# The attention stage of a Hyena and mixture-of-experts layer, written out over its 240 steps in place of a loop

### Which function is being tuned?

```python
h = _layer_norm(x, ln1_g, ln1_b)
q = ((x @ wq + bq) * HEAD_DIM ** (-0.5)).reshape(b, s, N_HEADS, HEAD_DIM)
k = (x @ wk + bk).reshape(b, s, N_HEADS, HEAD_DIM)
v = (x @ wv + bv).reshape(b, s, N_HEADS, HEAD_DIM)
scores = jnp.einsum('bqhd,bkhd->bhqk', q, k)
p = jax.nn.softmax(scores, axis=-1)
o = jnp.einsum('bhqk,bkhd->bqhd', p, v).reshape(b, s, d)     # b = 1, s = 2048, 16 heads of 8
...                                                          # then wo, residual, experts
```

### What was edited?

The five loops become Python loops: the same 240 steps stand one behind the other in each engine's instruction stream, with constants where the pass number went in. No operation, tile, buffer or wait between engines is added or taken away, and the steps keep their order.

```diff
--- before.py
+++ after.py
@@ -1073,7 +1073,7 @@
             for dst, src in ho_loads:
                 sp.dma_start(dst, src).then_inc(ho_loaded, 16)
             neg_rows(0, 0)
-            with sp.Fori(0, loops - 1) as it:
+            for it in range(loops - 1):
                 for r in range(G):
                     head(it * G + r, r, True)
             for h in range((loops - 1) * G, NH - 1):
@@ -1111,7 +1111,7 @@
             for e in range(2):
                 pool.wait_ge(w_hi_ready, e + 1)
                 ew.pool_lo(pool, e)
-            with pool.Fori(0, loops - 1) as it:
+            for it in range(loops - 1):
                 for r in range(G):
                     split_neg(it * G + (r + 1))
 
@@ -1157,7 +1157,7 @@
             take_neg(0, 0, 0, first=True)
             for s in range(LEAD):
                 exps(s, s)
-            with act.Fori(0, loops) as it:
+            for it in range(loops):
                 for q in range(body):
                     n = q + LEAD
                     exps(it * body + n, n, range(0, BEFORE_OUT))
@@ -1193,7 +1193,7 @@
                 maxima(t, t)
                 if t == NT - 1:
                     negate(0, first=True)
-            with dve.Fori(0, loops) as it:
+            for it in range(loops):
                 for q in range(body):
                     n = q + LEAD + AHEAD
                     maxima(it * body + n, n)
@@ -1262,7 +1262,7 @@
             for s in range(LEAD):
                 for c in range(CHUNK):
                     score(s, s, c)
-            with pe.Fori(0, loops) as it:
+            for it in range(loops):
                 for q in range(body):
                     n = q + LEAD
                     s = it * body + n
```

### What does the profiler show before the change?

How to read it: one execution, slowest core, us unless ns; L and a number is a source line. 1 busy time by engine, 2 the same in 40 slices (tenths; PEclk the granted TensorE clock), 3 DMA queues, 4 the chain that set the end, 5 groups by cost and what they waited for, 6 DMA issues and landing times. The chain is left out here.

```text
span 1261.2 us, 20304 instructions
## 1 busy us (share of the span) xinstructions
PE 1105.5 (88%) x6198; PEld 595.1 (47%) x6198; DVE 980.9 (78%) x1194; ACT 814.6 (65%) x1506; POOL 127.5 (10%) x178
## 2 busy tenths in 40 slices
PE   5799992379999989998999899989999968999994
PEld 2588882234333333333333333333333346777773
DVE  5866669278888878887889788878898557677677
ACT  4652521102788768876878678867888746788874
POOL 1400006611000000000000000000000007121110
PEclk9989995755999999998999899999999978999998
DMA  6140300530011011001001101110100201321001
GB/s 140 69 121 19 69 2 9 177 90 7 1 38 32 8 38 36 17 23 39 25 15 37 39 2 36 37 30 10 37 4 2 65 8 34 120 89 61 33 34 34
DMA packets 23922, 53.14 MB, mean 42 GB/s; under 512 B 5268, under 2 KB 16212, under 8 KB 19824
## 3 DMA queue, kind: packets, MB, share of 16 engines
q1 hardware_dynamic: 20557, 50.57, 13.1%
q10 hardware_dynamic: 3228, 1.18, 0.6%
q0 software_dynamic: 32, 0.00, 0.0%
HBM read 40.74 MB, written 6.41 MB: 37 GB/s over the span
## 5 line engine op out<-in xcount | busy, mean ns | idle before, releaser
L1180 DVE TENSOR_REDUCE at_maxes<-ps_m 128x1 f32<-128x1024 f32 x524 | 617.6, 1220 | 125.7 <-PE ps_m L1230 122.4
L1135 ACT ACTIVATE at_prob<-ps_s 128x512 f32<-128x512 f32 x1024 | 529.7, 602 | 158.1 <-PE ps_s L1217 135.1
L1230 PE MATMUL ps_m<-so_k,so_q 64*128 64x512 f32 x1048 | 433.1, 491 | 31.8 <-DMA so_q<-scr_q 25.1
L1217 PE MATMUL ps_s<-so_q,so_k 64*128 64x512 f32 x1024 | 381.9, 452 | 36.1 <-issue 12.4
L1217 PEld LDWEIGHTS ps_s<-so_q,so_k 64*128 64x128 f32 x1024 | 172.6, 187 | 333.0 <-ACT at_prob L1135 297.4
L1250 PE MATMUL ps_o<-at_prob,so_v 128*32 128x512 f32 x2048 | 283.7, 612 | 0.2
L1230 PEld LDWEIGHTS ps_m<-so_k,so_q 64*128 64x128 f32 x1048 | 182.9, 197 | 84.2 <-DVE at_maxes L1180 45.2
L1622 ACT ACTIVATE ex_hid<-ps_h,ex_b_e 128x512 f32<-128x512 f32 x128 | 90.6, 708 | 32.3 <-PE ps_h L1800 29.8
L1623 ACT ACTIVATE ex_hid_hi<-ps_h,ex_b_e 128x512 fp32r<-128x512 f32 x128 | 91.3, 713 | 0.0
L1584 DVE TENSOR_TENSOR ex_hid_lo<-ex_hid,ex_hid_hi 128x512 fp32r<-128x512 f32 x112 | 84.3, 793 | 0.0
L1250 PEld LDWEIGHTS ps_o<-at_prob,so_v 128*32 128x32 f32 x2048 | 41.2, 108 | 74.1 <-ACT at_prob L1135 50.7
(11 more groups left out here) (265 smaller groups left out, 1065.3 us busy)
## 6 DMA issues: line engine op xcount, KB each, us to landing
so_k<-scr_k SPq DMA_DIRECT2D x32, 256.0 KB
so_q<-scr_q SPq DMA_DIRECT2D x64, 128.0 KB
ex_gate_b<-scr_gate SPq DMA_DIRECT2D x8, 1024.0 KB, 4.8
ew_w<-in_L_ffn_w_dram SPq DMA_DIRECT2D x16, 256.0 KB, 3.5
hy_m_fwd<-in_c_fwd_dram SPq DMA_DIRECT2D x1, 2112.0 KB, 7.8
hy_m_inv_i<-in_c_inv_dram SPq DMA_DIRECT2D x1, 2112.0 KB, 8.5
hy_spec_re<-hy_spec_re SPq DMA_DIRECT2D x2, 1056.0 KB, 7.1
hy_spec_im<-hy_spec_im SPq DMA_DIRECT2D x2, 1056.0 KB, 11.8
```

The lines of the kernel that those rows point to most:

```text
L1135: act.activation(prob[n % 3][:, BANK * c:BANK * (c + 1)], score_bank(n, c), ACT.Exp)\
L1180: dve.tensor_reduce(maxes[:, n % NT, half:half + 1], ps_m[:, half, :], AX.X, ALU.max)\
L1217: pe.matmul(score_bank(n, c), k_op[b][0:TILE_ROWS, P * k:P * (k + 1)], q_op[b][0:TILE_ROWS, BANK * c:BANK * (c + 1)], start=True, stop=True)\
L1230: ins = pe.matmul(ps_m[:, c // 2, BANK * (c % 2):BANK * (c % 2 + 1)], q_op[b][rows, P * i:P * (i + 1)], k_op[b][rows, BANK * c:BANK * (c + ...
```

### What were the times without the change?

| | |
|---|---|
| time, median of 3 (lowest to highest) | 1262.51 us (1260.71 to 1264.12) |
| profiled execution | 1263.06 us, span 1261.2 us |
| PE busy | 1105.5 us (88%) |
| DVE busy | 980.9 us (78%) |
| ACT busy | 814.6 us (65%) |
| POOL busy | 127.5 us (10%) |
| mean granted TensorE clock | 0.926 of full speed |
| instruction queues (q8, q14) | 1.05 MB and 0.34 MB, 0.4% and 0.1% of the 16 DMA engines' span |

### What did the forecast say?

TensorE was taken to bound the attention stage between jumps, with the four jumps' stops on the path that sets the end; 1262.5 us less 25 us for the jumps gave 1237.5 us, range 1231 to 1245 us.

### What happened to the run time?

Change in run time: -2.4%.

Written out, the kernel takes 1231.55 us (median; 1231.5 to 1234.03), against 1261.75 us before (median of four executions). The ratio of the two is 0.9763 with a 95% interval of 0.9744 to 0.9782: about 30 us less. The profiled execution took 1234.03 us, the longest of its kernel's, over a span of 1232.2 us.

The account below looks back on a forecast made before the run.

Parts of the forecast that it names:

- Steps between jumps do not change, as TensorE bounds them: Attention stage between jumps: TensorE busy 19.27 of 20 us, a ScalarE step takes 2.62 us; no gain expected there.
- no gain from constants in place of computed counts: Waits in the attention steps: constants remove only work that the busy TensorE hides, so no gain.
- The jumps are on the path that sets the end, and their removal is a gain: The loop's four jumps back: removing them takes their stops off the path that sets the end, 25 us gained.
- 5.9 us a jump, 25 us for the four with an allowance: Price from VectorE's maxima lost in a 20 us window: 5.9 us a jump, 23.5 us for four, taken as 25.
- An allowance of 1.5 us: Around the four jumps: the loss reaches somewhat beyond the 20 us window, so 23.5 us was taken as 25 us.
- What a jump consists of: ScalarE's 5.2 us, TensorE's 3 us, and the lower clock behind it: At each jump ScalarE stands still 5.2 us, TensorE 3 us; behind it ScalarE waits 2.38 us, TensorE's clock 0.91.
- The longer straight stream could starve an engine in its middle: Counter-case: one stop in each of 15 heads loses 88 us, time about 1327 us; chance of slower 0.04.

### Why was the prediction right, and what it sized too small?

The forecast was 1237.5 us, within 1231 to 1245 us: a gain of 25 us from the jumps and none from the steps between them. The kernel took 1231.55 us, a gain of 30.2 us, and only 0.6 us above the lower edge of that range.

**The cause.** The loop's four jumps back made ScalarE and TensorE stop while they got the body's instructions again. From one eviction of a head's output to the next, the loop kernel took 48.56, 49.38, 48.62 and 48.60 us where a jump lay between and 42.21 to 42.54 us where none did; written out all 14 distances are 42.08 to 42.13 us. That is 26.8 us for the jumps and 1.9 us for the other heads, 28.6 us (with rounding) of the 30 us by which the median fell, from 1261.75 to 1231.55 us. The remainder lies within what single executions of the two kernels differ by.

**That it is instructions which are brought in again** is shown by kernels in which one engine alone had its loop. With ScalarE's alone (450 instructions a pass, four jumps) the kernel took 1257.69 us, and the instruction queues moved 17 packets more than written out; three of them came in the 13 us of the first jump's two stops, and four in the 113 us behind it. With TensorE's alone (1892 instructions a pass) it took 1256.09 us, also with 17 packets more. A part of both 17 belongs to the looped bodies, which are longer by their computed counts. With VectorE's alone (203 instructions a pass) it took 1235.03 us and moved three packets fewer than written out. VectorE with 404 instructions a pass and a single jump stopped for 2.68 us there, the queue that brings its instructions moved two packets from 569 to 574 us, the first of them within the stop, the head grew by 3.5 us and the kernel took 1238.43 us; with 69 instructions a pass and 14 jumps it stopped nowhere and took 1234.64 us. So the number of jumps alone does not set the price; whether the body stays does. Nor is it the bringing in as such: the written-out stream also got its instructions as it ran, 44 packets from 340 to 960 us, and ScalarE had no stop there.

The Trainium skill, in "Advanced Engine Details and Errata", section "ISA Cache", states that an engine holds 32 KB of instructions (TensorE 128 KB), and gives a line as 16 KB or 256 instructions. TensorE's packets agree with that line (1.05 MB / 64 = 16.4 KB); those of the other engines' queue are half of it (0.34 MB / 41 = 8.3 KB). An estimate from these figures of the Trainium skill is that 512 instructions would stay, and 2048 on TensorE. Bodies of 69 and 203 agree with it, those of 404, 450 and, on TensorE, 1892 do not, since they were got again; here the runs decide. Where the bodies lie in the lines was not tried.

The Trainium skill, in "Advanced Engine Details and Errata", section "Control Flow Timing", puts a compare-and-branch at about 108 ns. The trace of the kernel with 14 jumps has VectorE's branches back at 56 to 67 ns, and its heads, one jump each, took at most 0.12 us longer than written out.

**Step by step.**

- *Steps between jumps do not change, as TensorE bounds them.* Right in the main: 2.61 us a step in both kernels. Its corollary, no gain from constants in place of computed counts, missed 1.9 us. The runs place it on VectorE: heads without a jump took 42.08 to 42.15 us with ScalarE's or TensorE's loop alone, but about 42.2 us or more in every kernel in which VectorE looped, also with 69 instructions a pass. It is not the branch: with 404 instructions a pass and a single jump the looped heads without it took 42.2 us as well (two of them 42.6), and the last three, written out, 42.09 to 42.10 us. So it lies in the looped body, where the computed counts are what was added; that these are the reason was not tried alone.
- *The jumps are on the path that sets the end, and their removal is a gain.* Right. Reducing four jumps to one, on all engines, gave 1242.78 us, and the one head with a jump took 48.20 us.
- *5.9 us a jump, 25 us for the four with an allowance.* Too small; this is the mis-sized term, with 26.8 us measured. The estimate took the maxima that VectorE lost in one window of 20 us, against one undisturbed window, and multiplied it by four. By heads, the jumps cost 6.5, 7.3, 6.5 and 6.5 us. One window holds only about 15 maxima of 1.22 us, so that a fraction of one is already half a us, and the jump at 581 us, the dearest, was not measured at all. An allowance of 1.5 us brought 23.5 us to 25 us. Of the 30.2 us measured, 1.8 us above the forecast gain are the jumps', 1.9 us the other heads', and some 1.6 us lie outside the heads or in the differences of single executions.
- *What a jump consists of: ScalarE's 5.2 us, TensorE's 3 us, and the lower clock behind it.* Right as parts, but they are not a sum. Behind its stop at the first jump TensorE worked for some 4 us at a granted clock of 0.57 to 0.58. With TensorE's loop alone a mean stop of 3.0 us cost a head 5.7 us, and not for the clock alone: at one jump, with the full clock, two stops of 2.78 and 1.42 us cost 5.1 us. What the clock costs by itself stays open. With ScalarE's alone the four heads lost 6.7 us on average. Alone, the two loops cost 24.5 and 26.1 us, all five together 30.2 us: the engines stop at the same jump and the stops overlap, and each of the two loops alone keeps the kernel within 4 to 6 us of the time with all loops.
- *The longer straight stream could starve an engine in its middle.* It did not: in the written-out kernel, all within 42.08 to 42.13 us a head, ScalarE has no stop of its own in the stage, no wait for scores above 0.5 us, and the instruction queues moved 75 packets in place of 105.

GpSimd's and SyncE's loops were not tried alone. What ScalarE's or TensorE's loop alone leaves to the loop kernel is 4 to 6 us, in which every other engine's part is included. In the loop kernel GpSimd waited for VectorE and TensorE in 606 of the 620 us from 340 to 960 us, and SyncE for ScalarE and TensorE in 530, so a stop of theirs has room to hide; that it does was not shown.

### What carries over to other kernels?

Look at a loop's jump in the timeline of every engine: an idle time with the cause "issue" at each pass, and instruction packets that crowd behind the jump (here three in 13 us, then four in 113 us), are the signs that the engine fetches the body again. Write it out, or make the body short enough to stay (on VectorE 203 instructions stayed, 404 did not), on all engines that must keep step, since one engine's stop holds the others and the stops overlap. For the price of a rare event, measure the distance between two marks of the work that recur once per unit, with the event and without it, rather than the busy time lost in one window.

### What was not expected of the hardware?

- The stretch of straight code showed no wait for instructions, though they came in as it ran: 14 heads in 590 us, all within 0.05 us, with 29 packets of TensorE's queue and 15 of the others' from 340 to 960 us.
- With its loop alone ScalarE stopped twice behind each of four jumps (4.82 and 2.14 us at the first), and its queue moved 17 packets more than written out (8.3 KB each, TensorE's 16.4 KB).
- TensorE's branch back is recorded with 3.7 to 4.5 us at the loop kernel's four jumps and with 0.08 us where the loop ends; ScalarE's, with 0.05 us each, and its stop stands in the trace as idle time behind the branch.
- One place in VectorE's looped body costs up to 0.4 us a pass (heads of 42.3 to 42.6 us, at the second head of a pass with 48 or 96 steps, none with 16 steps). VectorE's trace has an idle time there between its own negation and the next maxima: 0.49 us in the first of five passes of 48 steps and 0.25 us in the others, 0.5 us in both passes of 96. What it waits for is open.
